# The order of the last attention pair's filler work in an eight-core transformer layer: last products interleaved with first halves, more empty places, one more chunk kept in SBUF

## The chip, the cores and the metric

One Trainium2 chip, all eight cores, each with its own copy of one program and its own data. A core has five instruction streams: PE (TensorE, matrix products), DVE (VectorE), ACT (ScalarE), POOL (GpSimd) and SP (SyncE, used here to issue DMAs); they run side by side and meet at semaphores. The metric is the device time in microseconds of the slowest core. Before the change it is 1989.78 us, the median of three runs (1987.59, 1989.78 and 2096.22).

## The reference

Cut to what is computed:

```
x = x + attention(layernorm(x))        # 4 sequences of 4096 tokens, width 1024
    xn = layernorm(x) * gamma
    q, k, v = xn @ Wq, xn @ Wkv        # 16 heads of 64
    q, k = rotary(q) / 8, rotary(k);   kt = k @ W_bilinear[h]
    out = softmax(q @ kt.T) @ v        # every token against all 4096
    return out @ Wo
x = x + moe(layernorm(x))              # 8 experts, the best 2 per token
    w, idx = top_k(x @ Wg.T + bg, 2);  w = softmax(w)
    y[e] = relu(x @ W1[e].T + b1[e]) @ W2[e].T + b2[e]
    return sum over the two chosen experts of w * y
```

## The kernel before, in words

Two cores share a sequence; each owns 2048 of its 4096 tokens, computes keys and values for all 4096 and queries for its own. The program has a beginning (layernorm, the first projections), eight **pairs** of heads, and the expert layer.

A pair is 128 steps: 4 chunks of 512 queries by 32 key tiles of 128. In a step `n` PE computes two score products into PSUM (`scores_pe`, L1083), ACT takes their exponentials (L1209), and PE then multiplies an earlier step's exponentials with the values (`values_pe`, L1100); every fourth step it also adds up the softmax denominators (`sums_pe`, L1115). A step's scores wait for the exponentials of two steps before, since two pairs of PSUM banks are used in turn. When a chunk is complete, DVE divides it (`divide_dve`: copies L1240 to L1255, reciprocals L1263, product L1275).

Between those products PE gets **filler**: in pairs 0 to 6 the projections of the next pair, in the last pair (number 7) the work after attention, as far as it can be done by then. The function `units_of_end` lists this filler in order, by letters:

- `o`, a first half: `out @ Wo` of 128 tokens and 512 columns over pairs 0 to 6, seven pieces of two matmuls (L597); DVE adds it to the residual (L668).
- `l`, a last product: the same over pair 7, one piece of two matmuls (L605). It needs the divided chunk of pair 7. DVE adds it (L674), takes statistics (L678), and after two of them aggregates (L683).
- `e`, `a`: DVE computes inverse roots (L744 to L761) and applies the layernorm (L767).
- `x`: PE turns the normalized tile (L613, eight transposes) and ACT copies it out of PSUM (L826).
- `g`: router products (L621), then DVE picks the two experts (L688 to L787).
- `p`: places in the expert buffers (L629 to L645 on PE, L704 to L818 on DVE, weights L794 to L805).
- `w`: an empty place, nothing to do.

All filler products use two PSUM banks in turn, so that a unit can start when the unit two before it has been emptied by DVE (or, for `x`, by ACT). `filling(7)` spreads the list: each step listed in `FILLED_END` gets some room (3.6 in the kernel before), pieces are taken until the room is used up (`COST`: an `o` piece, an `l` and a `w` count 1, an `x` piece 0.7, a `g` piece 0.4), and an `l` of round `c` is not given before step 32(c+1)+8. PE, DVE and ACT follow the same table, each in strict order. What finds no place is done after the last step. The three **rounds** (c = 0, 1, 2) of `units_of_end` deal with the chunks 0 to 2 of pair 7; the last chunk comes after the steps.

The divided chunks of pairs 0 to 6 go to DRAM (`aod`) as they are made (L1315 on SP), since the transposed activations still fill the SBUF region (`a_aoT`) where the first halves read them. When the last projection of pair 7 is done (in pair 6), SP loads six pairs back (L1325); the third chunk of pair 6 (chunk 26 of all) is written to DRAM and read back with the first two in a seventh load (L1330), and only the fourth (chunk 27) is divided straight into `a_aoT` (`dst` in `divide_dve`). The first `o` waits until all seven loads and the `Wo` load (L1379, POOL) have landed.

After a round's `p`, POOL writes the turned tokens to the expert buffers with indirect DMAs (L1392), two per tile of 128 tokens, each pair after the pair before has landed. The expert layer's first rows are read back (L1359, SP) when all 12 tiles of the first three rounds are written; then PE turns them (L1476) and starts the experts (L1539). After the last exponential ACT issues the 4 MB load of the first expert's second weights (L1221).

## Time and profile before

| | us |
|---|---|
| median of three runs | 1989.78 |
| the profiled execution | 1991.13 |
| its span, first to last instruction, slowest core (5) | 1989.2 |
| PE busy in it | 1776.2 (89%) |
| ACT busy | 1362.1 (68%) |
| DVE busy | 821.1 (41%) |
| spans of the eight cores | 1970.2 to 1989.2 |

A span leaves out what lies around the instructions (1.9 us here). The profile lists busy time, the time that an engine sat idle before an instruction, and the instruction (or DMA) whose semaphore ended that idle time. The granted clock is the share of full speed that TensorE had: 1.00 is 2.4 GHz, 0.50 is 1.2 GHz. The last pair lies between 1164 and 1388 us on the slowest core.

### The profile page before, as it was taken

To read this page: it belongs to the slowest core of one execution; us is meant where nothing else is said; L and a number is where in the kernel's file an instruction comes from. 1 tells how busy PE (TensorE), PEld (TensorE's weight loads), DVE (VectorE), ACT (ScalarE), POOL (GpSimd) and SP (SyncE) were. 2 spreads that over 40 slices of the span, in tenths; PEclk is the share of its full clock that TensorE was granted. 3 is DMA by queue.
4 is the path that set the end of the run, shared out by engine and by line. 5 is a ranking of instruction groups with operands and counts; after the bars stand their busy time and mean duration, and the time that the engine had idled before them with its cause. 6 is when DMAs were issued, how large, how long until landed. Compare 5 with 4: busy or idle time off the path is not lost.

```text
span 1989.2 us, 42244 instructions; the slowest of 8 cores (1970.2 to 1989.2 us)
## 1 busy us (share of the span) xinstructions
PE 1776.2 (89%) x14404; PEld 800.4 (40%) x14404; DVE 821.1 (41%) x1661; ACT 1362.1 (68%) x1439; POOL 195.9 (10%) x259
## 2 busy tenths in 40 slices
PE   1769999999999999999999888887289999999996
PEld 1542332342333333333332222232156566656662
DVE  4764544545544445445444526455501211121112
ACT  4669989999999999999999886665133233322330
POOL 0110000010000010000010000010300100110011
PEclk9999999999999999999999999999599999999998
DMA  9537576466465475465486591322639866666423
GB/s 266 144 69 91 85 99 96 83 103 109 85 105 92 90 111 96 88 105 94 79 120 111 101 196 44 148 109 94 226 99 319 229 199 218 180 195 173 147 38 49
DMA packets 87463, 252.89 MB, mean 127 GB/s; under 512 B 26705, under 2 KB 45266, under 8 KB 84562
## 3 DMA queue, kind: packets, MB, share of 16 engines
q0 software_dynamic: 48624, 115.26, 37.3%
q1 hardware_dynamic: 34880, 69.56, 10.7%
q10 hardware_dynamic: 3746, 65.28, 8.6%
q8 instruction: 127, 2.08, 0.4%
q14 instruction: 86, 0.70, 0.1%
HBM read 274.00 MB, written 116.93 MB: 197 GB/s over the span
## 4 chain that ended last, share of the span: by engine, by line
PE 64%; ACT 17%; issue 6%; DVE 6%; DMA 5%; ACTq 1%; POOL 0%; DVEq 0%; another core or an unknown queue 0%; POOLq 0%; SPq 0%
ACT arena L1209 16%; PE PB L1539 13%; PE PB L1100 11%; PE PB L1568 11%; PE PB L1083 11%; PE PB L415 5%; PE PB L1115 4%; PE PB L427 3%; PE PB L597 3%; DMA arena<-wkv 2%; PE PB L1556 1%; DMA aod<-arena 1%; DVE arena L674 1%; DMA arena<-arena 1%; PE PB L1476 1%
## 5 line engine op out<-in xcount | busy, mean ns | idle before, releaser
L1209 ACT ACTIVATE arena<-PB,arena 128x1024 bf16<-128x1024 f32 x1024 | 1101.1, 1114 | 135.7 <-PE PB L1083 103.9
L1083 PE MATMUL PB<-arena 64*128 64x512 bf16 x2048 | 405.3, 391 | 40.4 <-ACT arena L1209 38.4
L1100 PE MATMUL PB<-arena 128*64 128x512 bf16 x2048 | 408.9, 406 | 3.3 <-ACT arena L1209 3.3
L1083 PEld LDWEIGHTS PB<-arena 64*128 64x128 bf16 x2048 | 101.9, 93 | 399.5 <-issue 398.6
L1539 PE MATMUL PB<-arena 128*128 128x288 bf16 (+2 forms) x2048 | 255.2, 288 | 6.6 <-ACT arena L1487 6.6
L415 PE MATMUL PB<-arena 128*64 128x512 bf16 x1536 | 229.7, 383 | 23.0 <-DVE arena L463 14.3
L1635 DVE TENSOR_TENSOR arena<-arena,PB 128x512 f32<-128x512 f32 (+1 forms) x80 | 54.9, 687 | 441.0 <-PE PB L1568 417.7
L1496 ACT ACTIVATE arena<-PB,arena 128x288 bf16<-128x288 f32 (+2 forms) x256 | 128.3, 501 | 148.7 <-PE PB L1539 146.8
L1568 PE MATMUL PB<-arena 128*128 128x512 bf16 x1024 | 224.6, 379 | 1.6 <-ACT arena L1496 1.6
L1539 PEld LDWEIGHTS PB<-arena 128*128 128x128 bf16 x2048 | 201.1, 99 | 61.2 <-issue 9.8
L1100 PEld LDWEIGHTS PB<-arena 128*64 128x64 bf16 x2048 | 109.2, 107 | 225.5 <-issue 225.3
L488 DVE CAST arena<-PB 128x512 bf16<-128x512 f32 x96 | 66.3, 691 | 285.1 <-PE PB L415 284.9
L1487 ACT ACTIVATE arena<-PB 128x1024 bf16<-128x1024 bf16 (+1 forms) x40 | 35.7, 936 | 199.4 <-PE PB L1476 184.1
L1115 PE MATMUL PB<-arena 128*32 128x512 bf16 x2048 | 159.4, 388 | 0.0
L1568 PEld LDWEIGHTS PB<-arena 128*128 128x128 bf16 x1024 | 99.6, 98 | 118.1 <-issue 2.1
L427 PE MATMUL PB<-arena 128*64 128x256 bf16 x1536 | 118.3, 274 | 2.6 <-issue 2.6
L1263 DVE RECIPROCAL arena<-arena 128x128 f32<-128x128 f32 x128 | 118.0, 938 | 3.8 <-DVE arena L1255 0.5
L415 PEld LDWEIGHTS PB<-arena 128*64 128x64 bf16 x1536 | 87.0, 110 | 67.3 <-issue 27.2
L1451 POOL DMA_INDIRECT out<-arena x40 | 61.4, 1535 | 471.6 <-DVE arena L1640 436.5
L427 PEld LDWEIGHTS PB<-arena 128*64 128x64 bf16 x1536 | 84.9, 110 | 25.4 <-issue 6.2
L500 DVE CAST arena<-PB 128x512 bf16<-128x512 f32 x48 | 33.1, 690 | 140.6 <-PE PB L427 137.2
L597 PE MATMUL PB<-arena 128*64 128x512 bf16 x448 | 69.8, 421 | 16.6 <-DVE arena L674 6.5
(139 smaller groups left out, 1161.7 us busy)
## 6 DMA issues: line engine op xcount, KB each, us to landing
w1h<-w1t POOLq DMA_DIRECT2D x64, 512.0 KB, 5.7
w2h<-w2t POOLq DMA_DIRECT2D x64, 512.0 KB, 6.1
arena<-w2h ACTq DMA_DIRECT2D x8, 4096.0 KB, 17.0
arena<-w1h ACTq DMA_DIRECT2D x7, 4096.0 KB, 13.9
arena<-x_roll SPq DMA_DIRECT2D x48, 512.0 KB, 7.0
arena<-arena SPq DMA_DIRECT2D x168, 64.0 KB, 3.1
xbuf<-blank POOLq DMA_DIRECT2D x8, 1290.0 KB, 13.8
out<-arena SPq DMA_DIRECT2D x16, 512.0 KB, 2.7
```

The source lines that it names most:

```text
L415: r = e.matmul(bank[h * 64:(h + 1) * 64, :], w[:, piece * 128 + h * 64:piece * 128 + (h + 1) * 64], a_xnT[:, piece, i * 512:(i + 1) * 512] ...
L427: r = e.matmul(bank[h * 64:(h + 1) * 64, (tile % 2) * 256:(tile % 2 + 1) * 256], a_xnT[:, d, tok:tok + 64], a_wv[:, d * 256:(d + 1) * 256] ...
L488: e.tensor_copy(a_raw[n % 3], bank).then_inc(S["fe"], 1)
L597: r = e.matmul(bank[h * 64:(h + 1) * 64, :], a_aoT[:, tok:tok + 64], r_wo[:, piece * D + oh * 512:piece * D + (oh + 1) * 512], start=(piec ...
L1083: r = e.matmul(pb[(n % 2) * 2 + hp], a_kT[p % 2][hp * 64:(hp + 1) * 64, js * 128:(js + 1) * 128], a_qT[p % 2][hp * 64:(hp + 1) * 64, qc * ...
L1100: r = e.matmul(pb[4][hp * 64:(hp + 1) * 64, :], a_v[p // 2 % 2][:, v0:v0 + 64], a_p[n % NP][:, hp * 512:(hp + 1) * 512], start=(js == 0), ...
L1115: r = e.matmul(pb[5][part:part + 32, :], c_ones128b[:, 0:32], a_p[k % NP][:, hp * 512:(hp + 1) * 512], start=(k % 32 < 2), stop=(k % 32 >= ...
L1209: e.activation(out=a_p[n % NP], in_=PB[:, (n % 2) * 1024:(n % 2 + 1) * 1024], func=AF.Exp, bias=s_bias[:, p:p + 1]).then_inc(S["exp"], 1)
L1263: e.reciprocal(a_rec[:, part], a_rec[:, part]).then_inc(S["rec"], 1)
L1496: e.activation(out=f_hT[:, hf * CAP + c0:hf * CAP + c0 + width], in_=pb[n % 4][:, 0:width], func=AF.Relu, bias=c_b1[:, ex * 16 + hf:ex * 1 ...
L1539: r = e.matmul(pb[n % 4][:, 0:width], f_w1[ex % 2][:, d * HID + hf * 128:d * HID + (hf + 1) * 128], f_xT[:, d * CAP + c0:d * CAP + c0 + wi ...
L1568: r = e.matmul(pb[4 + k % 4], f_hT[:, hf * CAP + j * 128:hf * CAP + (j + 1) * 128], f_w2[ex % 2][:, hf * D + oh * 512:hf * D + (oh + 1) * ...
```

## The change

Four things are changed, all of them around the last pair. The round's list now alternates last products with first halves, with two empty places after each pair of last products, and has 21 empty places instead of 15. The filler starts at step 20 instead of 16, with more room per step. Chunk 26 is divided straight into `a_aoT`, as chunk 27 was; the six loads and a smaller seventh (two chunks) are issued together, and the units `o16` and on wait for chunk 26's division. Nothing is computed differently.

```diff
-            for i in range(10):
+            for i in range(8):
                 yield "o", i
             for c in range(3):
                 m, n = 4 * c, 8 * c
-                o = [("o", i) for i in range(n + 10, min(n + 18, 32))]
-                yield from (("l", n), ("l", n + 1), ("l", n + 2), o.pop(0), ("l", n + 3),
-                            ("l", n + 4), ("l", n + 5), ("w", 1), ("l", n + 6), ("w", 1),
-                            ("l", n + 7), ("e", m), ("e", m + 1), ("e", m + 2), ("e", m + 3),
-                            ("a", m), o.pop(0), ("a", m + 1), ("w", 8), ("x", m), ("a", m + 2),
-                            ("a", m + 3), ("w", 2), ("x", m + 1), ("w", 1), ("g", m), o.pop(0),
-                            ("x", m + 2), ("w", 1), ("g", m + 1), o.pop(0), ("x", m + 3))
+                o = [("o", n + 8 + k) for k in range(8)]
+                for k in range(3):
+                    yield from (("l", n + 2 * k), o[k], ("l", n + 2 * k + 1), ("w", 2))
+                yield from (("l", n + 6), ("w", 2), ("l", n + 7), ("e", m), ("e", m + 1),
+                            ("e", m + 2), ("e", m + 3), ("a", m), o[3], ("a", m + 1), ("w", 6),
+                            ("x", m), ("a", m + 2), ("a", m + 3), ("w", 2), ("x", m + 1),
+                            ("w", 2), ("g", m), ("w", 1), o[4], ("x", m + 2), ("w", 1),
+                            ("g", m + 1), o[5], ("x", m + 3))
                 if c:
                     yield "p", c - 1
-                yield from (("w", 1), ("g", m + 2), o.pop(0), ("g", m + 3))
-                yield from o
+                yield from (("w", 1), ("g", m + 2), o[6], ("g", m + 3), o[7])
...
-        FILLED_END = [off for off in range(16, 128) if off % 32 not in (1, 2, 3)]
+        FILLED_END = [off for off in range(20, 128) if off % 32 not in (1, 2, 3)]
...
-                if i == 24 and piece == 0:
-                    e.wait_ge(S["quo"], 28)
+                if i in (16, 24) and piece == 0:
+                    e.wait_ge(S["quo"], 27 if i == 16 else 28)
...
-                room += 3.6
+                room += 3.8 if off < 100 else 4.2
...
-            if c >= 27:
+            if c >= 26:
                 dst = a_aoT[:, p * OWN + qc * 512:p * OWN + (qc + 1) * 512]
-                if c == 27:
-                    e.wait_ge(S["fu"], unit_no[7, "z", 0] + 1)
+                if c == 26:
+
+                    e.wait_ge(S["fu"], unit_no[7, "k", 7] + 1)
...
-                    if n >= 32 and n % 32 == 25:
+                    if n >= 32 and n % 32 == 25 and n // 32 <= 26:
...
-                            e.wait_ge(S["ao0"], 16 * 12)
-                            e.wait_ge(S["ao1"], 16 * 12)
-                            for k in range(6):
-                                e.dma_start(out=a_aoT[:, k * OWN:(k + 1) * OWN],
-                                            in_=aod[k]).then_inc(S["aol"], 16)
-
-            e.wait_ge(S["ao0"], 16 * 14)
-            e.wait_ge(S["ao1"], 16 * 13)
-            e.dma_start(out=a_aoT[:, 6 * OWN:6 * OWN + 3 * 512],
-                        in_=aod[6][:, 0:3 * 512]).then_inc(S["aol"], 16)
+
+                            e.wait_ge(S["ao0"], 16 * 13)
+                            e.wait_ge(S["ao1"], 16 * 13)
+                            for k in range(7):
+                                width = OWN if k < 6 else 2 * 512
+                                e.dma_start(out=a_aoT[:, k * OWN:k * OWN + width],
+                                            in_=aod[k][:, 0:width]).then_inc(S["aol"], 16)
```

How PE's instructions stand in the first round, from its first last product on (L605 are last products, L597 first halves, L1083 scores, L1100 values, L1115 sums; all write PSUM). Before:

```order
L605 MATMUL PB<-arena 64x512 x6
L597 MATMUL PB<-arena 64x512 x2
L1083 MATMUL PB<-arena 128x512 x2
L1100 MATMUL PB<-arena 64x512 x2
L597 MATMUL PB<-arena 64x512 x8
L1083 MATMUL PB<-arena 128x512 x2
L1100 MATMUL PB<-arena 64x512 x2
L597 MATMUL PB<-arena 64x512 x4
L605 MATMUL PB<-arena 64x512 x2
```

In the change:

```order
L605 MATMUL PB<-arena 64x512 x2
L597 MATMUL PB<-arena 64x512 x6
L1083 MATMUL PB<-arena 128x512 x2
L1100 MATMUL PB<-arena 64x512 x2
L597 MATMUL PB<-arena 64x512 x8
L1083 MATMUL PB<-arena 128x512 x2
L1100 MATMUL PB<-arena 64x512 x2
L605 MATMUL PB<-arena 64x512 x4
L1115 MATMUL PB<-arena 32x512 x8
L1083 MATMUL PB<-arena 128x512 x2
L1100 MATMUL PB<-arena 64x512 x2
L597 MATMUL PB<-arena 64x512 x8
```

Three last products stood one behind the other, and five more follow in the next rows; now one or two stand together with the seven pieces of a first half between. The eighth is given at step 49 instead of 44, the first turned tile (`x`) at step 53 instead of 49.

PE again, near the end of the last pair, from the last product of the second round's places (`p1`, its L636) on. Before:

```order
L636 MATMUL PB<-arena 128x8
L1083 MATMUL PB<-arena 128x512 x2
L1100 MATMUL PB<-arena 64x512 x2
L621 MATMUL PB<-arena 128x8 x8
L597 MATMUL PB<-arena 64x512 x4
L1083 MATMUL PB<-arena 128x512 x2
L1100 MATMUL PB<-arena 64x512 x2
L597 MATMUL PB<-arena 64x512 x8
L1083 MATMUL PB<-arena 128x512 x2
```

In the change:

```order
L636 MATMUL PB<-arena 128x8
L1083 MATMUL PB<-arena 128x512 x2
L1100 MATMUL PB<-arena 64x512 x2
L621 MATMUL PB<-arena 128x8 x8
L597 MATMUL PB<-arena 64x512 x4
L1115 MATMUL PB<-arena 32x512 x8
L1083 MATMUL PB<-arena 128x512 x2
L1100 MATMUL PB<-arena 64x512 x2
L597 MATMUL PB<-arena 64x512 x10
L1083 MATMUL PB<-arena 128x512 x2
```

Before, two more steps' scores follow behind these rows, five in all; in the change the third is the last of the pair, so that `p1` stands two steps nearer to the end. The third round's places (`p2`) stood in the last step; they now stand behind the last sums, together with the last five pieces (ten L597) of `o31`.

SP, from the loads into `a_aoT` on. Before:

```order
L1325 DMA arena<-aod 128x2048 x6
L1315 DMA aod<-arena 128x512
L1330 DMA arena<-aod 128x1536
L1337 DMA arena<-x_roll 128x1024 x6
L1348 DMA out<-arena 128x1024 x4
```

In the change:

```order
L1328 DMA arena<-aod 128x2048 x6
L1328 DMA arena<-aod 128x1024
L1335 DMA arena<-x_roll 128x1024 x6
L1346 DMA out<-arena 128x1024 x4
L1351 DMA arena<-x_roll 128x1024 x4
```

The write of chunk 26 is gone, and nothing stands between the six loads and the seventh.

## Rows read from the trace of the kernel before

**Rows 1.** All cores: span, mean granted TensorE clock; the slowest.

```profile
core 5: 1989.2 us, clock 0.965
```

**Rows 2.** Around the seventh load: timeline of SP and POOL, chain of waits, one landing.

```profile
1132.72 6.21 SPq L1325 DMA_DIRECT2D arena<-aod  x6
1149.16 0.55 POOL L1379 DMA_DIRECT2D arena<-wo  x1 [0.92 <-PE PB L446]
...
1151.59 20.46 DMA aod<-arena
...
DMA to landing us min/median/max: 24.4/24.4/24.4
```

**Rows 3.** Timeline of PE at the first half that comes first, cores 5 and 4.

```profile
1183.38 1.92 PE L597 MATMUL PB<-arena 128*64 128x512 bf16 x8 [3.37 <-DMA arena<-aod]
...
1175.02 1.05 PE L597 MATMUL PB<-arena 128*64 128x512 bf16 x8 [0.78 <-DMA arena<-aod]
```

**Rows 4.** PE's waits within the last pair: us in total, times, longest.

```profile
PE PB L605 <- DVE arena L674: 6.9, 9, 1.5
PE PB L597 <- DVE arena L674: 6.5, 6, 1.4
...
PE PB L605 <- DVE arena L668: 0.6, 2, 0.3
```

**Rows 5.** Busy time by stretch: length, PE, PEld, DVE, ACT, POOL; PEclk, DMA.

```profile
1163.80:1180.00 16.20, 13.27 (x96) 3.94 (x94) 5.90 (x9) 16.20 (x17) 0.00 (x0) 1.00 0.97 134
1181.80:1188.60 6.80, 5.22 (x24) 1.58 (x24) 0.69 (x1) 1.11 (x1) 0.00 (x0) 0.50 1.01 382
...
sum 27.20, PE 24.55 PEld 6.88 DVE 17.52 ACT 9.20 POOL 0.00; mean PE 4.91 PEld 1.38 DVE 3.50 ACT 1.84 POOL 0.00
```

**Rows 6.** Timeline of DVE: two additions of last products; roots and first application.

```profile
1222.50 0.69 DVE L674 TENSOR_TENSOR arena<-arena,PB 128x512 f32<-128x512 f32 x1
1225.64 0.69 DVE L674 TENSOR_TENSOR arena<-arena,PB 128x512 f32<-128x512 f32 x1
...
1236.90 0.17 DVE L744 TENSOR_SCALAR arena<-arena 128x4 f32<-128x4 f32 x1
...
1240.15 0.81 DVE L767 TENSOR_SCALAR arena<-arena 128x1024 bf16<-128x1024 f32 x1
```

**Rows 7.** Timeline of PE through one filled step, with the sums before it.

```profile
1207.30 0.62 PE L1115 MATMUL PB<-arena 128*32 128x512 bf16 x8
1207.85 0.39 PE L1083 MATMUL PB<-arena 64*128 64x512 bf16 x2
...
1208.41 1.03 PE L597 MATMUL PB<-arena 128*64 128x512 bf16 x8
1209.37 0.39 PE L1083 MATMUL PB<-arena 64*128 64x512 bf16 x2
```

**Rows 8.** Timeline behind the last exponential: POOL, ACT, SP and PE.

```profile
1381.51 0.96 POOL L1392 DMA_INDIRECT xbuf<-arena  x1 [43.24 <-DVE arena L805]
...
1386.63 1.11 ACT L1209 ACTIVATE arena<-PB,arena 128x1024 bf16<-128x1024 f32 x1 [0.19 <-PE PB L1083]
...
1388.19 0.96 POOL L1392 DMA_INDIRECT xbuf<-arena  x1 [0.85 <-DMA xbuf<-arena]
...
1389.76 0.34 ACTq L1221 DMA_DIRECT2D arena<-w2h  x1
...
1393.64 1.12 POOL L1392 DMA_INDIRECT xbuf<-arena  x1 [0.27 <-issue]
...
1408.44 0.96 POOL L1392 DMA_INDIRECT xbuf<-arena  x1 [0.72 <-DMA xbuf<-arena]
...
1428.71 0.96 POOL L1392 DMA_INDIRECT xbuf<-arena  x1 [1.18 <-DMA xbuf<-arena]
...
1433.88 0.38 SPq L1359 DMA_DIRECT2D arena<-xbuf  x1
...
1438.43 1.87 PE L1476 MATMUL PB<-arena 128*128 128x128 bf16 x16 [8.71 <-DMA arena<-xbuf]
```

## The prediction

> **What bounds the kernel now.** I first read the spans of the cores: the slowest, core 5, takes 1989.2 us [rows 1], and all sums below are for it. The profiled execution itself took 1991.13 us, 1.35 above the median of the runs, 1989.78; at the end I take that off. Then I looked at the last pair alone, from 1163.8 [rows 5] to its last exponential at 1386.63 [rows 8]: 222.8 us for 128 steps. In the first 16 of them, which have no filler, 16.20 us pass while ACT is busy all the time and PE 13.27 us [rows 5]: ACT sets the pace, 1.01 us a step. A filled step is PE's: scores at 1207.85, four pieces of a first half at 1208.41, the next scores at 1209.37, so 1.52 us [rows 7]. The last pair is therefore PE's own work plus PE's waits, and the view to read is who PE waited for.
>
> Three things stand out. The first `o` waits 3.37 us for the seventh load [rows 3], and after it TensorE has 0.50 of its clock, 1.2 GHz, for 6.8 us [rows 5]. Last products that stand together wait for DVE to empty a bank: 6.9 us before last products and 6.5 us before the first halves behind them, 15 waits, 13.4 us [rows 4]. And in five further stretches, 27.2 us together, the clock is 1.2 GHz [the sum in rows 5].
>
> Behind the last exponential something else ends last. PE's first turn of expert rows waits 8.71 us for a DMA [rows 8]: the rows are read back at 1433.88, when POOL's chain of indirect writes is through. So a gain in the pair is worth what it moves that chain.
>
> **The change, part by part.**
>
> *1. Chunk 26 and the seventh load.* Its write, issued at 1151.59, took 20.46 us [rows 2] and its load came after that. In the change all seven loads follow each other at 1132.72; even if one takes the 20.46 us of that write, the last, issued by about 1140, has landed at 1160. The `Wo` load, which the first `o` also waits for, lands 24.4 us after 1149.16, at 1173.6 [rows 2]. The first `o` comes at step 20, not before 1163.8 + 20 x 1.01 = 1184.0. Nothing there waits, with 10 us to spare. Saved: 3.4 us of waiting, and half of the 5.22 us that PE was busy at 1.2 GHz [rows 5], 2.6: **-6.0**. On core 4 the wait is 0.78 us and the eight matmuls behind it take 1.05 instead of 1.92 us [rows 3]: there it is -0.8, but core 4 is not the slowest. The direct division waits for the seventh pair's last key projection, which is done when SP issues the loads at 1132.72 (they wait for it too); chunk 26 was ready for its write at 1151.59 [rows 2], so that costs nothing.
>
> *2. Last products and first halves in turn.* Per pair of last products DVE needs 3.14 us (1222.50 to 1225.64) and 0.69 for the first half between, an addition of the same size [rows 6]: 3.8 us. PE now has between two pairs of last products a first half (seven pieces, 0.24 us each: 0.96 for four, rows 7), two empty places and about three steps, 4.2 us. So DVE keeps up, and a wait of the shortest kind is left, 0.3 us [rows 4], at the second of each pair, nine times: -13.4 + 2.7 = **-10.7**. Bounds: -13.4 if they all go, -5.4 if only the order within a pair changes and every second wait (0.9 us on average, 13.4 over 15) stays.
>
> *3. The slow stretches.* In the 27.2 us PE was busy 24.55 us at half clock [rows 5]: at full clock 12.3 us less. They lie where the last products wait. Part 4 brings a new wait in each round, and I take one stretch of 6.8 us for each: 20.4 of 27.2 us stay, **-3.1**. Bounds: -12.3 and, if they double, +12.3.
>
> *4. Turned tiles wait for DVE.* From the last-but-one last product of a round, DVE needs 3.14 us for two, 3.25 for the roots (1236.90 to 1240.15) and 0.81 for the first application [rows 6]: 7.2 us. Between its eighth last product and its first turned tile PE has two filled steps (1.52 each), one set of sums (0.55, from 1207.30 to 1207.85, rows 7) and two steps without filler (1.01 each): 5.6 us. Before, the backlog of the eight was paid at the last products; the turned tile came late enough. New wait 1.6 us, three times: **+4.8**; bounds 0 and twice that, since I read neither DVE's state nor PE's at that point from a row.
>
> *5. More empty steps.* A step without filler leaves PE idle for 1.01 - 0.56 (scores and values, 1207.85 to 1208.41) - 0.14 (a quarter of the sums) = 0.31 us; by the busy time of rows 5 only 0.18. Four more such steps at the start and 18 empty places more (six a round, 3.8 to a step, so 4.7 steps): 8.7 x 0.31 = **+2.7**, at least 1.6. The pieces that are not done there are done later in fuller steps; that costs PE the same time.
>
> *6. Work left behind.* Ten matmuls of `o31` leave the pair: five pieces, **-1.2**. They and `p2` (some two dozen narrow products, under 1 us) now stand behind the sums, and DVE does `p2` before it divides the last chunk, which comes about 2.5 us later after the last exponential. PE waits 8.71 us for the DMA there [rows 8], which covers it; without that cover it costs 2.5.
>
> The pair: -6.0 - 10.7 - 3.1 + 4.8 + 2.7 - 1.2 = **-13.5**.
>
> *7. The indirect writes.* They begin when DVE has the second round's places and weights (L805), at 1381.51, 5.1 us before the last exponential, and a pair of them goes out when the pair before has landed. The second pair is out at 1388.19, before ACT issues the 4 MB load at 1389.76; the third, out at 1393.64, meets that load and the fourth is out only at 1408.44, 14.8 us later. From there each takes (1428.71 - 1408.44)/4 = 5.1 us [rows 8]. In the change `p1` is two filled steps nearer to the last exponential, some 3.5 us, so the first pair goes out 1.6 us before it. The second then goes out 5 us later, at about the last exponential + 4, behind the load's issue at + 3.1: it, and not the third, is held until the load is through, and one pair more comes after it: **+5.1**. Bounds: 0 and +5.1.
>
> Sum: -13.5 + 5.1 = -8.4. From 1991.13 that is 1982.7, less 1.35: **1981.4 us**.
>
> **Rivals.**
>
> *A, the whole gain comes through.* If the second pair slips out before the load holds it, part 7 is 0: 1976.3. For it: it misses by about 1 us. Against: the load's issue hangs on the last exponential, as the last steps do. The Trainium skill's page "DMA: Bandwidth & Descriptors", section "Queues, rings and completion order", says that a DMA engine takes turns between the queues it has work for, a packet at a time. By that a pair beside the load would take about twice as long as alone, as an estimate 10.2 us, two pairs would pass during the load, and part 7 would be nearly nothing; the 14.8 us of the one pair [rows 8] speak against it.
>
> *B, DVE stays the bound.* The additions and statistics are the same, 24 of each; if the waits at the last products only move to the turned tiles, part 2 is paid back in part 4 and the slow stretches stay: -6.0 + 2.7 - 1.2 + 5.1 = +0.6, 1990.4. For it: in these stretches DVE is the releaser in all three [rows 4]. Against: in the 27.2 us DVE was busy only 17.52 [rows 5], so it has room between.
>
> *C, slower: the half clock takes over.* The rounds get 18 empty places and a wait at the turned tile, and if TensorE goes to 1.2 GHz at both, each 6.8 us of it costs 3.1 us (12.3 x 6.8/27.2). With eight such stretches (54.4 us) instead of my three, the time is 1981.4 + 5 x 3.1 = 1996.9; from six on it is no faster than before. Against: in the 16 steps without filler the granted clock is 1.00 [rows 5], since scores and values go on; an empty place is such a step. The page "TensorE: Matmul & The Clock Gate" of the Trainium skill, section "Loop structure matters more than you think", wants bursts of matmuls to follow each other without waits, or else the array falls back to half clock; by that rule the added places speak against this change, and the first 16 steps show that it does not bite while scores go on.
>
> *D, the first `o` waits as before*, since `Wo` or the seven loads land late: part 1 is 0, 1987.4. Against: the 10 us to spare.
>
> **How the numbers follow.** Chances: the forecast 0.5, A 0.2, B 0.15, C 0.1, D 0.05. The forecast's own range is 1977 to 1988, from the bounds of parts 2 and 4. Taking in A with part 2 at its better bound and part 4 at half (1976.3 - 2.7 - 2.4 = 1971) and B (1990.4) leaves C out and little at the lower end: 1971 to 1991. Two per cent of 1989.78 is 39.8 us, about what a measurement of this kernel can tell from no change. No case reaches 1950 or 2029.6: faster 0.01, within 0.97, slower 0.02.
>
> **What would show it.** Right: no wait of the first `o` for a DMA and a clock of 1.00 from step 20 to the first last product; PE's waits for L674 under 4 us; waits of the turned tiles (L613) for DVE's application of about 1.6 us, three times; some 207 to 212 us from the pair's first to its last exponential; the second pair of indirect writes of the second round issued after ACT's load, and the rows read back some 52 us behind the last exponential (47.3 before, rows 8). Wrong: waits for L674 of 8 us or more (B), granted clock of 0.50 for 40 us or more in the pair (C), the third pair held by the load again (A).

## The result, and the profile after

The changed kernel takes **1977.67 us** (median of 4 runs, 1976.58 to 1980.3), the kernel before on the same chip 1989.8; the ratio is 0.9942 [0.9922, 0.9962]. It is faster by 0.4 to 0.8%, which is "within 2%", and 3.7 us below the 1981.4 us forecast. All ratios here, and the times of the table below, leave out executions in which one half of the chip ran at a lower clock.

The profiled execution took 1980.3 us. Its slowest core is 7, but core 5, the one of the prediction, is close to it; the rows below are of core 5, so that they answer to those of before. Spans and clocks [rows 1]:

```profile
core 5: 1976.3 us, clock 0.968
core 7: 1978.4 us, clock 0.967
```

The timeline of PE at the first `o` (L597): start, duration, instruction; a wait would stand in brackets at the end, as in [rows 3].

```profile
1183.17 0.41 PE L1100 MATMUL PB<-arena 128*64 128x512 bf16 x2
1183.41 1.03 PE L597 MATMUL PB<-arena 128*64 128x512 bf16 x8
```

There is none: step 20 comes at 1183.41 and the loads are there. PE's waits inside the last pair, 1163.2 to 1369.96 (waiter, what it waited for: us in total, times, longest), answering to [rows 4]:

```profile
PE PB L613 <- DVE arena L767: 7.8, 3, 2.7
PE PB L1083 <- ACT arena L1209: 6.4, 15, 0.8
PE PB L597 <- ACT arena L826: 3.2, 4, 0.9
PE PB L605 <- DVE arena L1276: 3.1, 2, 1.8
PE PB L621 <- ACT arena L826: 2.2, 2, 1.1
PE PB L597 <- DVE arena L688: 1.9, 1, 1.9
PE PB L605 <- issue: 1.6, 9, 0.2
PE PB L597 <- DVE arena L674: 1.4, 3, 0.7
PE PB L597 <- DVE arena L668: 0.6, 2, 0.3
```

The waits for L674, 13.4 us before, are down to 1.4. A new one is at the head of the list: the turned tile (L613) waits for DVE's application (L767), three times 2.6 us. Busy time by stretch (length, PE, PEld, DVE, ACT, POOL, granted clock, DMA share, GB/s), the first 16.7 us of the pair, the stretch of the first `o`, and all stretches at half clock with their sum, answering to [rows 5]:

```profile
1163.30:1180.00 16.70, 13.45 (x98) 4.06 (x96) 5.90 (x9) 16.70 (x17) 0.00 (x0) 1.00 0.98 170
1183.40:1190.20 6.80, 6.80 (x60) 2.56 (x60) 2.93 (x4) 4.91 (x6) 0.00 (x0) 1.00 0.86 320
1235.70:1242.50 6.80, 6.12 (x36) 2.31 (x36) 3.30 (x5) 3.58 (x4) 0.00 (x0) 0.50 0.58 190
1269.90:1273.30 3.40, 3.40 (x18) 0.92 (x14) 0.69 (x1) 1.11 (x1) 0.00 (x0) 0.51 0.00 0
1293.80:1297.20 3.40, 3.40 (x20) 0.81 (x12) 2.00 (x3) 1.83 (x2) 0.00 (x0) 0.52 0.81 264
1348.40:1355.20 6.80, 6.02 (x44) 2.62 (x46) 3.73 (x7) 4.17 (x4) 0.00 (x0) 0.51 0.46 154
...
sum 20.40, PE 18.93 PEld 6.66 DVE 9.72 ACT 10.70 POOL 0.00; mean PE 4.73 PEld 1.67 DVE 2.43 ACT 2.67 POOL 0.00
```

Behind the first `o` the clock is 1.00 where it was 0.50; 20.4 us at 1.2 GHz are left, against 34.0 before (27.2 and the first `o`'s 6.8). Then the tail, POOL, ACT, SP and PE behind the last exponential at 1369.95, answering to [rows 8]:

```profile
1368.26 0.96 POOL L1390 DMA_INDIRECT xbuf<-arena  x1 [37.87 <-DVE arena L805]
...
1369.95 1.11 ACT L1209 ACTIVATE arena<-PB,arena 128x1024 bf16<-128x1024 f32 x1 [0.62 <-PE PB L1083]
1372.40 0.34 ACTq L1221 DMA_DIRECT2D arena<-w2h  x1
1372.75 0.96 POOL L1390 DMA_INDIRECT xbuf<-arena  x1 [2.30 <-DMA xbuf<-arena]
1374.77 0.96 POOL L1390 DMA_INDIRECT xbuf<-arena  x1 [1.06 <-issue]
...
1388.37 0.96 POOL L1390 DMA_INDIRECT xbuf<-arena  x1 [12.64 <-DMA xbuf<-arena]
...
1420.78 0.38 SPq L1357 DMA_DIRECT2D arena<-xbuf  x1
...
1425.74 1.87 PE L1474 MATMUL PB<-arena 128*128 128x128 bf16 x16 [10.00 <-DMA arena<-xbuf]
```

The second pair of indirect writes goes out at 1372.75 and 1374.77, behind the 4 MB load at 1372.40, and the next write only at 1388.37. The rows are read back 50.8 us behind the last exponential; it was 47.3.

So core 5 adds up as far as the first turn: the pair went from 222.8 to 206.7 us, **-16.1**; the first turn of expert rows moved from 51.8 to 55.8 us behind the last exponential, **+4.0**; the pair starts 0.6 earlier. Together -12.7, and the span went from 1989.2 to 1976.3, -12.9. That the two agree is partly luck, since behind the first turn two differences cancel. The first expert product, before and after, and PE's waits for expert rows from the first turn on, after:

```profile
1445.74 4.64 PE L1539 MATMUL PB<-arena 128*128 128x256 bf16 x21 [5.45 <-ACT arena L1487]
...
1429.56 15.67 PE L1537 MATMUL PB<-arena 128*128 128x256 bf16 x124 [1.96 <-issue]
...
PE PB L1474 <- DMA arena<-xbuf: 12.1, 2, 10.0
```

Before, this product came 7.3 us after the first turn, in the change 3.8: of the +4.0 only 0.5 us is left at the first product. From there to the end core 5 took 543.4 us before and 546.7 after, 2.1 of it a second wait for expert rows.

### The profile page after: what moved, and what is told of

The parts are those of the page before. It is cut to its first block, busy times and chain, and to the rows that moved or that the text cites. A ratio compares the mean times of both kernels' runs of the same rounds, so it can differ in the third digit from the quotient of the medians.

```text
span 1978.4 us, 42240 instructions; the slowest of 8 cores (1957.9 to 1978.4 us)
## 1 busy us (share of the span) xinstructions
PE 1767.6 (89%) x14404; PEld 800.9 (40%) x14404; DVE 821.9 (42%) x1661; ACT 1362.8 (69%) x1439; POOL 195.6 (10%) x259
## 4 chain that ended last, share of the span: by engine, by line
PE 61%; ACT 18%; DMA 8%; issue 6%; DVE 5%; ACTq 1%; POOL 0%; DVEq 0%; POOLq 0%; SPq 0%
ACT arena L1209 18%; PE PB L1537 11%; PE PB L1100 11%; PE PB L1566 11%; PE PB L1083 10%; PE PB L415 5%; PE PB L1115 4%; DMA arena<-xbuf 3%; PE PB L427 3%; DMA arena<-wkv 3%; DMA xbuf<-arena 3%; PE PB L597 2%; PE PB L1554 1%; PE PB L1474 1%; DMA arena<-arena 1%
## 5 line engine op out<-in xcount | busy, mean ns | idle before, releaser
L1083 PE MATMUL PB<-arena 64*128 64x512 bf16 x2048 | 402.8, 389 | 40.3 <-ACT arena L1209 38.3
L1100 PE MATMUL PB<-arena 128*64 128x512 bf16 x2048 | 406.5, 404 | 3.3 <-ACT arena L1209 3.3
L1083 PEld LDWEIGHTS PB<-arena 64*128 64x128 bf16 x2048 | 101.8, 93 | 395.0 <-issue 394.0
L415 PE MATMUL PB<-arena 128*64 128x512 bf16 x1536 | 233.3, 389 | 21.2 <-DVE arena L463 13.8
L1100 PEld LDWEIGHTS PB<-arena 128*64 128x64 bf16 x2048 | 109.0, 106 | 223.6 <-issue 223.4
L1115 PE MATMUL PB<-arena 128*32 128x512 bf16 x2048 | 159.8, 389 | 0.0
L1037 POOL DMA_DIRECT2D w2h<-w2t x64 | 33.1, 517 | 443.7 <-PE PB L1100 428.9
## 6 DMA issues: line engine op xcount, KB each, us to landing
arena<-w2h ACTq DMA_DIRECT2D x8, 4096.0 KB, 18.3
```

The source lines that it names most:

```text
L415: r = e.matmul(bank[h * 64:(h + 1) * 64, :], w[:, piece * 128 + h * 64:piece * 128 + (h + 1) * 64], a_xnT[:, piece, i * 512:(i + 1) * 512] ...
L1083: r = e.matmul(pb[(n % 2) * 2 + hp], a_kT[p % 2][hp * 64:(hp + 1) * 64, js * 128:(js + 1) * 128], a_qT[p % 2][hp * 64:(hp + 1) * 64, qc * ...
L1100: r = e.matmul(pb[4][hp * 64:(hp + 1) * 64, :], a_v[p // 2 % 2][:, v0:v0 + 64], a_p[n % NP][:, hp * 512:(hp + 1) * 512], start=(js == 0), ...
L1115: r = e.matmul(pb[5][part:part + 32, :], c_ones128b[:, 0:32], a_p[k % NP][:, hp * 512:(hp + 1) * 512], start=(k % 32 < 2), stop=(k % 32 >= ...
```

## The experiments

Ten kernels ran. In the table the time is the median, "cores" the mean span of the eight cores over the executions timed, which hangs less on the one core that happens to be last; from the profiled execution come, as medians of the eight cores, the length of the last pair, its part at half clock, the issue of the rows' read-back and the first expert product, both counted from the last exponential. All in us. The kernel before was timed anew beside each group of kernels; the mean of its cores was 1979.2 beside e1 to e4, 1980.2 beside e6 to e9 and 1978.7 beside e5 and e10, so that kernels of different groups compare by their ratios. The first row has the time as measured beside the change and the cores as measured beside e1 to e4.

| kernel | time | ratio to before | cores | pair | half clock | read back | first product |
|---|---|---|---|---|---|---|---|
| before | 1989.8 | | 1979.2 | 220.8 | 29.0 | 46.7 | 54.9 |
| the change | 1977.7 | 0.9942 [0.9922, 0.9962] | 1967.9 | 204.9 | 13.7 | 51.3 | 60.6 |
| e1 chunk only | 1990.9 | 1.0006 [0.9979, 1.0032] | 1980.2 | 217.4 | 27.3 | 51.5 | 61.2 |
| e2 order only | 1981.2 | 0.9956 [0.9938, 0.9974] | 1970.7 | 205.3 | 17.1 | 52.5 | 62.0 |
| e3 late load | 1972.0 | 0.9907 [0.9871, 0.9943] | 1959.6 | 204.4 | 11.9 | 40.2 | 50.4 |
| e4 early places | 1971.5 | 0.9905 [0.9869, 0.9941] | 1960.9 | 205.0 | 18.8 | 37.4 | 49.6 |
| e6 before, late load | 1983.5 | 0.9945 [0.9921, 0.9970] | 1972.5 | 221.0 | 30.7 | 36.7 | 47.3 |
| e7 chunk, late load | 1983.0 | 0.9942 [0.9914, 0.9971] | 1970.6 | 217.4 | 27.3 | 34.7 | 47.1 |
| e8 first half in the gap | 1976.9 | 0.9932 [0.9906, 0.9957] | 1966.1 | 211.2 | 25.6 | 39.6 | 49.0 |
| e9 ten empty places | 1968.8 | 0.9889 [0.9854, 0.9924] | 1958.2 | 199.3 | 10.2 | 40.6 | 50.9 |
| e5 start at step 16 | 1983.1 | 0.9959 [0.9932, 0.9985] | 1970.4 | 206.1 | 17.1 | 51.2 | 60.5 |
| e10 ten places, late load | 1967.2 | 0.9878 [0.9863, 0.9893] | 1956.2 | 199.6 | 10.2 | 33.9 | 50.9 |

**e1 and e2: the change cut in two.** e1 is the kernel before with the chunk-26 part alone, e2 the change without it.

```diff
 e1, to the kernel before
-            if c >= 27:
+            if c >= 26:
...
+                            for k in range(7):
+                                width = OWN if k < 6 else 2 * 512
 e2, to the change
-            if c >= 26:
+            if c >= 27:
...
+                            for k in range(6):
```

> The kernel before with one part of the change: chunk 26 is divided straight into SBUF and the seven loads follow each other; the filler's order, start (step 16) and room are those of before. Theory (part 1 of the prediction: the wait for the seventh load costs the slow cores 3.4 us and then half the clock for a while, 6.0 us together): no wait of the first first-half for a DMA on any core; first to last exponential of the last pair 216 to 218 us on all cores (before 217.2 to 224.3), where cores that waited little gain 1 us and those that waited long 5 to 7; what follows the last exponential unchanged, 52 to 61 us to the first expert product; total 1983 to 1986. Rival (the wait is made up later, since filler left over then meets steps with room): pair as before, 217 to 224, total 1990.

> The change without its chunk 26 part: that chunk goes to DRAM and back as before; order, start at step 20 and room are the change's. Theory (the order at the last products carries the gain, and the start at step 20, at 1184 us, already comes after the seventh load's landing at 1172 to 1183): the first first-half waits 0 to 1 us, pair 203 to 208 us, total 1976 to 1981, the same as the change. Rival (the chunk kept in SBUF carries its own part, 6 us on slow cores): the first half waits 3 us or more, half clock behind it, pair 209 to 213, total 1982 to 1985.

In e1 no first `o` waits, on any core, and the pair is 3.4 us shorter on the median core. The time is the same. What the pair gained went out again behind the last exponential: read back at 51.5 instead of 46.7 us, with the same pair of writes held as before. POOL and SP of core 5 there, whose last exponential is at 1376.0:

```profile
1383.14 0.96 POOL L1390 DMA_INDIRECT xbuf<-arena  x1 [0.27 <-issue]
1398.20 0.96 POOL L1390 DMA_INDIRECT xbuf<-arena  x1 [14.10 <-DMA xbuf<-arena]
...
1427.12 0.38 SPq L1357 DMA_DIRECT2D arena<-xbuf  x1
```

Over the cores the next pair comes free at 23.7 us (second write; 21.5 before), and the writes from there on take 5.25 us a pair (4.94). The load takes 18.7 us from issue to landing (17.4). What slows all three is open. The cores' last exponentials lie within 7 us of each other (1371 to 1379), within 12 before (1374 to 1387), but each core's times count from its own first instruction. By the time stamps of the packed traces only some of the cores start together (before: 0, 2, 4 and 6 within 0.4 us, the others 0.9 to 6.2 ms later), so these figures do not say how far the eight loads overlap.

e2 keeps nearly the whole gain: pair 205.3 us. With the filler starting at step 20, the first `o` still waits on two of its cores, 0.25 and 0.88 us. So order, later start and room carry the gain together (no run has the order alone), and in the change the chunk part is worth little: 1970.7 against 1967.9 in the mean of the cores, with ratios whose intervals overlap.

**e3 and e4: who holds the writes.** e3 is the change with ACT's issue of the load moved behind its last turned tile; e4 the change with a round's places (`p`) given earlier in the next round.

```diff
 e3
-            e.wait_ge(S["cast"], 16 * 16 * NEXP)
-            e.dma_start(out=f_w2[0], in_=w2h[0]).then_inc(S["wa2"], 16)
             for kind, i, piece, last in left:
...
+            e.wait_ge(S["cast"], 16 * 16 * NEXP)
+            e.dma_start(out=f_w2[0], in_=w2h[0]).then_inc(S["wa2"], 16)
 e4
-                            ("x", m), ("a", m + 2), ("a", m + 3), ("w", 2), ("x", m + 1),
-                            ("w", 2), ("g", m), ("w", 1), o[4], ("x", m + 2), ("w", 1),
-                            ("g", m + 1), o[5], ("x", m + 3))
+                            ("x", m), ("a", m + 2), ("a", m + 3))
                 if c:
                     yield "p", c - 1
+                yield from (("w", 2), ("x", m + 1),
+                            ("w", 2), ("g", m), ("w", 1), o[4], ("x", m + 2), ("w", 1),
+                            ("g", m + 1), o[5], ("x", m + 3))
```

> The change with one thing more: ACT issues the 4 MB load of the first expert's second weights not right behind the last exponential (at +2.4 us) but after its last copy of a turned tile (at about +43). Theory (part 7: one pair of indirect writes is held until that load is through, 14 to 18 us instead of 5): no pair takes more than 8 us, the eighth pair of the two rounds is out at +36 to +40 instead of +43 to +51, and the rows are read back when DVE and PE are through with the last places, at +45 to +48 (now +46.6 to +56.2); first expert product at +50 to +54 (now 53.7 to 67.9); total 1967 to 1973, if the load lands (about +60) before the second layer wants it. Rival 1 (the writes are slow by themselves or by the stores to the output): same times as the change, 1976 to 1980. Rival 2 (the load is now late): PE waits for it before the second layer, 5 to 10 us, total 1978 to 1985.

> The change with the places of a round (p) given earlier in the next round: behind its first turned tile and the applications of the third and fourth, instead of behind the fourth turned tile; everything else as in the change. Theory (part 7: the chain of indirect writes begins with p1, and how many pairs meet the 4 MB load decides): the first pair of the second round goes out 12 to 15 us before the last exponential instead of 1.7, four pairs are out before or as the load begins, the held pair is the fourth or the fifth, and the rows are read back at +42 to +48; the pair is at most 2 us longer for DVE's work in a busier place; total 1969 to 1974. Rival (DVE's 3 us for the places delay the turned tiles, where PE waits 7.9 us already): pair 208 us or more, total 1977 or more.

Both hold, and in both the rows are back earlier than was expected (40.2 instead of 45 to 48 us, 37.4 instead of 42 to 48). With the load out of the way no pair is held (the writes of core 0 follow each other every 3.7 to 7.8 us), the rows are read back 11 us earlier, and the first product stands at 50.4, where it waits for the last chunk (its division and what DVE and PE do with it up to its places) and, on six of the eight cores, no longer for the rows. With the places earlier, three or four pairs are through before the load begins; one is still held, but fewer stand behind it, and the result is the same to 0.5 us.

**e6 and e7: does e1's gain come through without the load?** The same two moved lines as in e3, on the kernel before and on e1.

```diff
-            e.wait_ge(S["cast"], 16 * 16 * NEXP)
-            e.dma_start(out=f_w2[0], in_=w2h[0]).then_inc(S["wa2"], 16)
             for kind, i, piece, last in left:
...
+            e.wait_ge(S["cast"], 16 * 16 * NEXP)
+            e.dma_start(out=f_w2[0], in_=w2h[0]).then_inc(S["wa2"], 16)
```

> The kernel before, with ACT's issue of the 4 MB load of the first expert's second-layer weights moved behind its last turned tile (as in the run e3_late_load, some 44 us behind the last exponential instead of 3). Theory (the load holds one pair of indirect writes for some 15 us, in the kernel before too): no pair is held, the rows are read back about 37 us behind the last exponential instead of 46.7 (median of the cores), the first expert product then waits for the last chunk's division alone, some 49 us behind the last exponential instead of 54.8, and the run takes 1983 to 1985 us. Rival (the writes are slow by themselves and the load only shares the blame): read back at 44 or later, time 1988 to 1990.

> The kernel before with the chunk-26 part of the change alone (as in e1_chunk_only) and the late load of e6_before_late. In e1_chunk_only the pair was 3.4 us shorter on the median core and the total no shorter. Theory (what the chunk part gains is lost again behind the last exponential, in the writes beside the load): with the load out of the way the first expert product stands 49 to 50 us behind the last exponential here as in e6_before_late, and this kernel is 3 to 5 us faster than it, 1979 to 1981 us. Rival (the gain is lost elsewhere, in the cores' waits for shared memory in the experts or in the slowest core's own later work): time equal to e6_before_late within 1 us, with the part behind the first expert product longer by the 3 us.

e6 is as expected: the load's place alone is worth 7.7 us in the mean of the cores, without any change to the pair. e7 is not. Its first product stands at 47.1 us on the median core, 47.3 in e6, and its pair is 3.5 us shorter; but of that 1.8 us arrive in the mean of the cores and 0.5 in the time. The last core of its profile shows one place where it went. SP, ACT and PE of core 5, in the order of time:

```profile
1418.41 0.38 SPq L1357 DMA_DIRECT2D arena<-xbuf  x1
...
1418.53 0.34 ACTq L1228 DMA_DIRECT2D arena<-w2h  x1
...
1439.36 1.87 PE L1474 MATMUL PB<-arena 128*128 128x128 bf16 x16 [19.23 <-DMA arena<-xbuf]
```

Here the writes were late (41.3 us behind the last exponential, 34.7 on the median core), so the read-back of the rows was issued 0.12 us ahead of the load, and it landed 20.8 us later, about when the load did. In e10 the same transfer, issued 13 us before the load, lands in 3.8 us:

```profile
DMA to landing us min/median/max: 3.8/3.8/3.8
```

The load no longer holds a pair of writes but, on that core, the read behind them. Cores 0 and 7 of that profile lose 6.2 and 4.9 us at the second expert's rows; but so does core 6 of e6, 6.8 us, so that this is no loss of e7 alone. Whether core 5's is the loss in the other executions too was not tried.

**e8 and e9: the new wait of the turned tiles.** Both start from e4. e8 puts a first half into the gap ahead of each round's first turned tile; e9 makes the gap longer, with nothing but scores going on.

```diff
 e8
-                            ("e", m + 2), ("e", m + 3), ("a", m), o[3], ("a", m + 1), ("w", 6),
-                            ("x", m), ("a", m + 2), ("a", m + 3))
+                    o[4], ("w", 2), ("x", m), ("a", m + 2), ("a", m + 3))
...
+                yield from (("w", 2), ("x", m + 1), o[5], ("g", m), ("w", 3), ("x", m + 2), ("w", 2), ("g", m + 1), o[6], ("x", m + 3), ("w", 1), ("g", m + 2), ("w", 1), ("g", m + 3), o[7])
 e9
+                    ("w", 10), ("x", m), ("a", m + 2), ("a", m + 3))
```

> The change with the early places of e4_early_places (the release of chunk c-1 behind the next chunk's first turned tile), and in the pair's chunks a first half (o, eight products of 512 columns) ahead of each chunk's first turned tile in the place of four of the six empty places there; later first halves move up by one accordingly, and some empty places fill the holes. Theory (part 4: the turned tile waits for VectorE's application, 2.6 us three times, and the clock halves behind the waits): the three waits go, the pair is 196 to 199 us instead of 205, the total 1963 to 1966 against 1971.8 of e4_early_places. Rival (VectorE is the bound at that place, so the wait comes back at the next first half that needs its bank, or at the next chunk): pair 203 to 205, total 1970 to 1972.

> The change with the early places of e4_early_places, and ten empty places instead of six ahead of each chunk's first turned tile; nothing else is moved (the turned tiles come one step of the scores later). Theory (the turned tile only comes too early; the scores that go on in an empty place are work enough for the clock): the waits for VectorE's application fall from 2.6 us to under 1 us each, pair 196 to 200, total 1963 to 1967. Rival (what counts is work in the gap): waits gone but the half-clock stretches grow from 19 us a core to 25 or more, pair 202 to 204, total 1968 to 1971.

e8 fell short of both expectations: pair 211.2. PE's waits in the pair of its core 4, which takes 212.3 us (205.6 in e4):

```profile
PE PB L630 <- DVE arena L669: 6.0, 2, 3.2
PE PB L614 <- DVE arena L669: 5.3, 2, 4.1
```

All of PE's listed waits there are 31.3 us, 26.0 in e4; 3.4 us more at half clock make up, at the price of part 3 of the prediction, for the rest of the 6.7. L669 is DVE's emptying of a first half. The work that was to fill PE's gap needs DVE, and stands on DVE ahead of the very things that PE waits for: the turned tile (L614) and the places (L630).

e9 is as its theory says in the pair, 199.3 us, though not by the way it says. The waits of the turned tiles fall from 7.8 to 4.2 us, not below 3, and PE's waits for ACT's evacuations (L827) grow by about as much, on core 5 from 3.1 to 7.4; all its waits together stay, 26.1 and 26.7 us. What goes is half clock: from 18.8 to 10.2 us on the median core, from 27.3 to 6.8 on core 5. PE's first turned tile of the first round on core 5 and the granted clock behind it, in e4:

```profile
1237.37 0.80 PE L614 MATMUL PB<-arena 128*128 128x128 bf16 x6 [2.57 <-DVE arena L768]
...
1237.40:1243.00 5.60, 5.60 (x34) 2.12 (x34) 2.59 (x4) 3.10 (x4) 0.00 (x0) 0.50 0.60 209
```

and in e9, with the next wait, for ACT, and the clock behind that:

```profile
1229.47 0.49 PE L614 MATMUL PB<-arena 128*128 128x128 bf16 x6 [1.37 <-DVE arena L768]
...
1229.50:1235.40 5.90, 4.47 (x46) 2.02 (x46) 3.17 (x8) 4.90 (x5) 0.00 (x0) 1.00 0.58 204
...
1234.60 0.41 PE L598 MATMUL PB<-arena 128*64 128x512 bf16 x2 [1.37 <-ACT arena L827]
...
1235.40:1238.80 3.40, 3.40 (x18) 0.93 (x14) 0.00 (x0) 1.17 (x2) 0.00 (x0) 0.50 1.23 357
```

In e4 the 5.6 us behind the wait of 2.57 us run at 1.2 GHz. In e9 the clock stays full behind the turned tile's 1.37 us and is halved behind the next wait, of the same length. Nor does half clock follow every wait as long as e4's. The third round's first turned tile on core 1 of the change, and the clock behind it:

```profile
1340.89 0.61 PE L613 MATMUL PB<-arena 128*128 128x128 bf16 x8 [2.65 <-DVE arena L767]
...
1340.90:1348.00 7.10, 7.05 (x69) 3.16 (x70) 3.87 (x9) 6.07 (x7) 0.00 (x0) 1.00 0.45 148
```

So the length of one wait does not decide alone. That the longer gap leaves less half clock is shown by the eight cores' sums; by which of the waits is not.

Of the 5.7 us that the pair gained, 3.7 arrive in the mean of the cores, each kernel taken against the kernel before as timed beside it (18.3 and 21.9 us); the ratios of the times have overlapping intervals. A part is lost in the experts: on two cores the second expert's rows come late. Core 0 is one of them; its DMA engines were busy to 0.90 and 1.00 from 1440 to 1520 (last but one column), but those of core 6, where no rows come late, to 1.03 and 0.99. Core 0, then core 6:

```profile
PE PB L1475 <- DMA arena<-xbuf: 9.4, 1, 9.4
...
1440.00:1480.00 40.00, 36.87 (x254) 22.63 (x256) 5.39 (x11) 12.80 (x21) 4.31 (x3) 1.00 0.90 258
1480.00:1520.00 40.00, 39.13 (x321) 29.00 (x320) 3.60 (x8) 18.46 (x35) 2.97 (x2) 1.00 1.00 290
...
1440.00:1480.00 40.00, 38.03 (x273) 23.77 (x274) 5.71 (x9) 13.30 (x22) 3.13 (x3) 1.00 1.03 330
1480.00:1520.00 40.00, 39.95 (x292) 28.38 (x291) 3.12 (x7) 15.55 (x31) 2.08 (x2) 1.00 0.99 287
```

So full DMA engines alone do not make the rows late; what does is open.

**e5: the later start.** The change with its filler from step 16 on, as before.

```diff
-        FILLED_END = [off for off in range(20, 128) if off % 32 not in (1, 2, 3)]
+        FILLED_END = [off for off in range(16, 128) if off % 32 not in (1, 2, 3)]
```

> The change with its filler starting at step 16 of the scores as before, not at step 20. Theory (part 5: the later start leaves more steps in the pair without filler work; with the first rows on chip at step 16, as e1_chunk_only showed, four more steps can be filled): pair 203.5 to 205 us against 204.9 of the change, total 1976 to 1978, no difference that can be measured. Rival (the first rows are not always there at step 16, since the alternating order asks for them faster): a DMA wait of 1 us or more ahead of the first last products, half clock up from 13.7 us to over 20, pair 206 to 209, total 1979 to 1982.

No first `o` waits, on any core, so the rival's cause is not there; but the pair is 206.1 us, 1.2 longer than the change's, as the rival has it, and the half clock 3.4 us more, 1.5 us at the price of part 3. The cores' mean is 2.5 us longer, in another group of runs, and the intervals of the two ratios overlap. So four more empty steps at the start do not measurably lengthen the pair. Why there is more half clock without them is not shown.

**e10: what the runs point to.** e9 with the late load of e3.

> e9_w10 (the change, early places, ten empty places ahead of each chunk's first turned tile) with the late load of e3_late_load, to see whether the two add. Theory (in e9_w10 the first expert product waits for the last chunk's division, 50.9 us behind the last exponential, and no longer for the rows, read back at 40.6; so the load's place is covered): first product at 50 to 51 again, total 1967 to 1970 as e9_w10's 1968.8. Rival for (e9_w10 lost 9 us on two cores to the second expert's rows, which come late while the DMA engines are full; a load moved out of the first 20 us leaves the writes earlier and those rows earlier): these waits go, total 1964 to 1966. Rival against (the load, now from some 42 us on, stands among the experts' weights and makes those rows later still): waits on more cores, total 1971 to 1975.

1967.2 us, ratio 0.9878 [0.9863, 0.9893]: faster than the kernel before and than the change, whose interval lies above it. The first product stays at 50.9 us, as expected. The cores' mean is 2.1 us below e9's, but that of the kernel before is 1.5 lower too where e10 was timed; the 0.6 us left are too little to tell. One core instead of two waits for its second expert's rows. The tail of its slowest core, 4 (last exponential at 1363.4), SP, ACT and PE:

```profile
1395.91 0.38 SPq L1358 DMA_DIRECT2D arena<-xbuf  x1
...
1408.72 0.34 ACTq L1227 DMA_DIRECT2D arena<-w2h  x1
1409.31 0.19 PE L630 MATMUL PB<-arena 128*128 128x32 bf16 x1 [2.06 <-DVE arena L788]
...
1411.04 1.86 PE L1475 MATMUL PB<-arena 128*128 128x128 bf16 x16 [0.73 <-DVE arena L717]
```

The rows are back long before PE turns them; the third round's places (L630), on DVE, now come last.

## Why the prediction was right, point by point

Sign and mechanisms were right but for part 5. The span of core 5, for which the sum was made, fell by 12.9 us instead of 8.4: 2.6 us of the difference lie in the pair (-16.1 instead of -13.5, and 206.7 us just under the 207 to 212 named), 1.1 at the first turn (+4.0 instead of +5.1), 0.6 in the pair's start. The time, a median of slowest cores, lies 3.7 us below the forecast.

*1, the seventh load.* Right in the mechanism: no wait, and clock 1.00 behind it. By itself, in e1, it shortens the pair by 3.4 us on the median core and by 3.5 on core 5, where -6.0 was taken: there the half clock fell only from 34.1 to 30.7 us, so half of what was won behind the first `o` came back elsewhere in the pair. What the prediction did not see is that this alone would not shorten the run: e1's ratio is 1.0006. It asked only what a shorter pair does to the order of writes and load; in e1 that order stayed, and load, held pair and later writes were all slower; why is open.

*2, last products in turn.* Right: 13.4 us of waits for DVE became 1.4, and nine new ones of 0.2 us stand at L605, 1.6 in all: -10.4 where -10.7 was taken. The profile names no releaser for the nine ("issue"), so that they are the short waits for DVE that the prediction left is not shown.

*3, slow stretches.* 20.4 us were to stay on core 5 and 20.4 stayed; the one behind the first `o` went too. The mechanism is right (17.0 us lie behind the three turned tiles), the exact number is luck: there are four stretches, not three, one of 3.4 us stands behind a last product's wait for its chunk (L1276), and the other seven cores have 10.2 to 13.7 us. At the price of part 3 (12.3 us for 27.2) the 13.6 us less are 6.1 us, the -3.1 and the clock's share of part 1.

*4, turned tiles.* The mechanism is right, the term was too small: 7.8 us instead of 4.8, inside its bounds of 0 and 9.6. The Trainium skill's page "TensorE: Matmul & The Clock Gate", section "Loop structure matters more than you think", wants matmuls back to back, and what it shows to cost the array its full clock is a long wait for a DMA before each. The waits here are shorter and for DVE, and the trace has both: a clock of 0.50 behind e4's 2.57 us, full clock behind the 2.65 us of core 1. An empty place is no such wait, since scores go on in it: e9 has twelve more than e4 and 8.5 us less at half clock on the median core. So the prediction read the rule too widely where it held it against the added places.

*5, more empty steps.* This term failed: +2.7 was taken, at least 1.6. Idle time in steps without filler shows as PE waiting for ACT's exponential, and on core 5 that wait fell, from 7.5 to 6.4 us. The four empty steps at the start add 0.6 us to it; in the rounds, for which 18 more empty places were counted as 4.7 empty steps, it is 1.7 us less. The step that failed is that count. By the prediction's own rows a step with two pieces in it has 0.56 + 0.14 + 0.48 = 1.18 us of work for PE, more than ACT's 1.01, so that an empty place beside them leaves no idle time; only a run of places makes an empty step. That is worked out, not shown; it fits e9, where ten places in a row instead of six raise the wait from 6.1 to 6.9 us. Why the rounds lose 1.7 us is open.

*6, work left behind.* The -1.2 in the pair is plain from the order; that the last chunk's later division is covered by the DMA wait holds too, since PE still waits 10.00 us for the rows behind it. In e3, where the rows are early, the cover is gone: the first product stands 50.4 us behind the last exponential, 47.3 in e6, which has the order of before; that is 3.1 us, where the prediction said 2.5.

The waits of core 5 close the sum. All of PE's listed waits in the pair fell from 36.8 to 28.2 us: -3.4, -10.4 and +7.8 from parts 1, 2 and 4, and -2.6 from all the rest, for which no part stood. With -6.1 for the clock and -1.2 for the work left behind that is -15.9, measured -16.1. PE's busy time within the pair, from which the last two can be checked, fell from 185.6 to 177.8 us, -7.8 where they make -7.3.

*7, the indirect writes.* Right in every step on core 5: first pair 1.7 us before the last exponential (forecast 1.6), second pair behind the load, held for 12.64 us, one pair more after it. The order by itself, 0.35 us on this core, is not what counts: on four cores the second pair's first write was issued 0.4 to 0.6 us ahead of the load, and that pair was held all the same. Over the cores the released pair comes at 21.1 us (21.5 before), and then six intervals of 5.06 us to the read-back instead of five of 4.94: 51.3 instead of 46.7. e3 and e4 show that load and places are the two ends of it. The prediction went wrong in its use of the Trainium skill's page "DMA: Bandwidth & Descriptors", section "Queues, rings and completion order", by which an engine takes turns between its queues packet by packet. Its "twice as long as alone" takes all packets to last equally long; so it had two pairs pass during the load, and held the 14.8 us of the one pair against the rule. The trace agrees with the rule, as far as packets counted over all engines can show it. DMA packets on core 5 from 1378 to 1386, while the packets of the load and of the held pair were under way (queue: packets, MB, share of 16 engines' time):

```profile
q10 hardware_dynamic: 83, 2.72, 95.4%
q0 software_dynamic: 71, 0.26, 9.8%
```

The load (q10) and the writes (q0) move packets about one for one (104 and 103 in the kernel before, core 5, from 1394 to 1405), but by these rows a packet of the load has 33 KB and takes 1.5 us, one of the writes 4 KB and 0.2 us. The load has 144 packets and a pair of writes 160, so that one pair passes, and comes through about when the load has landed.

Of the rivals, A fell by the same rows; B, since the waits did not come back in full (1.4 and 7.8 against 13.4); C, since half clock fell from 34.0 to 20.4 us on core 5; D, since no first `o` waits.

## What to carry to other kernels

Before a stretch is made shorter, look at what runs beside its end: here one 4 MB load, 3 us behind the last exponential, held whatever small transfer was issued beside it, and moving two lines gained 7.7 us on the mean core, about two thirds of what the whole reordering gained. A gap in front of a waiting engine is filled with work that does not need the engine it waits for, and otherwise left empty: in e8 a first half in it made the pair 6 us longer, in e9 four more empty places made it 6 us shorter. Where the slowest of eight cores counts, the mean over the cores shows a gain of 1.8 us that the time does not, and two kernels are compared by the kernel before as timed beside each.

## What the runs showed of the hardware

A small transfer issued beside a large load landed with it, in either direction: a pair of indirect writes, some 5 us else, took 14 to 19 us beside the load on the eight cores of the change, and a read-back issued 0.12 us ahead of the load took 20.8 us, 3.8 when it was alone. The engines moved packets of both about one for one, and one of the load took 1.5 us, one of the writes 0.2. So here a small transfer with about as many packets as the load lasted about as long as the load.

Half clock followed a wait of 2.57 us and one of 1.37 us and did not follow others of 2.65 and 1.37 us: no length of a wait told the two apart here.
